# The gate's third group in every third wide part: evicted and added by VectorE instead of by ScalarE and GpSimd

### What is the reference?

```python
def dequant(q, s, g=128):             # one scale for each output row and each 128 inputs
    O, In = q.shape
    return (q.reshape(O, In // g, g).astype(s.dtype) * s[:, :, None]).reshape(O, In)

def _L0_ffn_ref(x, gate_q, gate_s, up_q, up_s, down_q, down_s):
    Wg, Wu, Wd = dequant(gate_q, gate_s), dequant(up_q, up_s), dequant(down_q, down_s)
    gate_score = jax.nn.silu(jnp.einsum('bsh,ih->bsi', x, Wg))       # i: 1792 rows
    intermediate = gate_score * jnp.einsum('bsh,ih->bsi', x, Wu)
    return jnp.einsum('bsi,hi->bsh', intermediate, Wd)
```

### What was edited?

In the wide parts 4, 7, 10 and 13 (`serial`), the gate's group 2 is no longer evicted by ScalarE into `f_b` and added by GpSimd; VectorE scales and adds it to `f_g` at its eviction, between groups 1 and 3. Silu then waits for VectorE's group 3 instead of for GpSimd's sum. The other twelve parts keep their instructions. The waits' counts follow from the lists of evictions.

```diff
-ACT_EVICTS = [(0, 0), (0, 2), (1, 0)]
-DVE_EVICTS = [(0, 1), (0, 3), (1, 1), (1, 2), (1, 3)]
+def serial(p):
+    return 3 < p < NP - 1 and p % 3 == 1
+
+def act_evicts(p):
+    return [(0, 0), (1, 0)] if serial(p) else [(0, 0), (0, 2), (1, 0)]
+
+def dve_evicts(p):
+    return [(0, 1), (0, 2), (0, 3), (1, 1), (1, 2), (1, 3)] if serial(p) else [(0, 1), (0, 3), (1, 1), (1, 2), (1, 3)]
+
+def act_count(p, m, k):
+    return sum(len(act_evicts(x)) for x in range(p)) + act_evicts(p).index((m, k)) + 1
+def dve_count(p, m, k):
+    return sum(len(dve_evicts(x)) for x in range(p)) + dve_evicts(p).index((m, k)) + 1
+def added_gates(p):
+    return sum(not serial(x) for x in range(p))
...
             def silu(p):
-                act.wait_ge(g_sum, p + 1)
+                if serial(p):
+                    act.wait_ge(dve_evict, dve_count(p, 0, 3))
+                else:
+                    act.wait_ge(g_sum, added_gates(p + 1))
...
-                evict(p, 0, 2)
+                if not serial(p):
+                    evict(p, 0, 2)
...
             for p in range(NP):
                 if p > 0:
                     product(p - 1)
-                add_gate(p)
+                if not serial(p):
+                    add_gate(p)
...
                 dve.wait_ge(lv_mm, group(p, m, k))
-                dve.wait_ge(act_evict, p * len(ACT_EVICTS) + (3 if m == 1 else 1))
-                n = p * len(DVE_EVICTS) + DVE_EVICTS.index((m, k))
+                dve.wait_ge(act_evict, act_count(p, m, 0))
                 if k > 1:
-                    dve.wait_ge(dve_evict, n)
+                    dve.wait_ge(dve_evict, dve_count(p, m, k) - 1)
...
+                if serial(p):
+                    evict(p, 0, 2)
                 evict(p, 0, 3)
```

More of the change, by code:

```diff
@@ L241, in wait_evicted @@
         def wait_evicted(eng, p, m, k):
-            if (m, k) in ACT_EVICTS:
-                eng.wait_ge(act_evict, p * len(ACT_EVICTS) + ACT_EVICTS.index((m, k)) + 1)
+            if (m, k) in act_evicts(p):
+                eng.wait_ge(act_evict, act_count(p, m, k))
             else:
-                eng.wait_ge(dve_evict, p * len(DVE_EVICTS) + DVE_EVICTS.index((m, k)) + 1)
+                eng.wait_ge(dve_evict, dve_count(p, m, k))
         def scale_of(p, m, k):
@@ L953, in evict @@
                 else:
-                    wait(act, g_sum, p)
+                    wait(act, g_sum, added_gates(p))
                     out_ = f_b[:, 0:width(p)]
@@ L996, in evict_down @@
                     n = down_count(i, d, batches, added_by_pool) - 1
-                    act.wait_ge(g_sum, NP)
+                    act.wait_ge(g_sum, added_gates(NP))
                     act.wait_ge(h_done_ffn, NP)
@@ L1142, in add_gate @@
                 w = slice(0, width(p))
-                pool.wait_ge(act_evict, p * len(ACT_EVICTS) + 2)
-                pool.wait_ge(dve_evict, p * len(DVE_EVICTS) + 2)
+                pool.wait_ge(act_evict, act_count(p, 0, 2))
+                pool.wait_ge(dve_evict, dve_count(p, 0, 3))
                 nc.gpsimd.tensor_tensor(f_g[:, p % 2, w], f_g[:, p % 2, w], f_b[:, w], ALU.add).then_inc(g_sum, 1)
@@ L1150, in product @@
                 pool.wait_ge(g_silu, p + 1)
-                pool.wait_ge(dve_evict, (p + 1) * len(DVE_EVICTS))
+                pool.wait_ge(dve_evict, dve_count(p, 1, KT - 1))
                 nc.gpsimd.tensor_tensor(f_u[:, p % 2, w], f_u[:, p % 2, w], f_th[:, w], ALU.mult).then_inc(h_done_ffn, 1)
```

### Where does the old version spend its time?

One profiled execution on the slowest core, in us unless ns is written; L12 is line 12 of the kernel. 1 busy time (PEld: TensorE's weight loads), 2 busy tenths in 40 slices (PEclk: granted clock), 3 DMA queues, 4 the chain that ended last, 5 costly groups with the idle time before them and its releaser, 6 DMA issues.

```text
span 1071.6 us, 17432 instructions
## 1 busy us (share of the span) xinstructions
PE 1024.5 (96%) x5576; PEld 836.7 (78%) x5576; DVE 847.7 (79%) x1328; ACT 673.9 (63%) x1269; POOL 725.7 (68%) x681
## 2 busy tenths in 40 slices
PE   5899999999999999999999999999999878999994
PEld 4678888888888888888888888888888756777883
DVE  6878777778787777777777878786878998888887
ACT  3766665757575667666756566665755545778653
POOL 5257666676676757675757685758574675899986
PEclk9999999999999999999999999999999988999998
DMA  6142325332433343324432433333223330222222
GB/s 246 60 118 74 101 59 133 80 89 66 122 89 80 69 119 90 79 76 116 99 86 68 134 97 77 85 104 98 71 59 89 96 95 9 73 77 71 67 60 79
DMA packets 114074, 95.35 MB, mean 89 GB/s; under 512 B 5313, under 2 KB 95553, under 8 KB 112961
## 3 DMA queue, kind: packets, MB, share of 16 engines
q1 hardware_dynamic: 113984, 94.24, 31.7%
HBM read 91.60 MB, written 2.62 MB: 88 GB/s over the span
## 4 chain that ended last, share of the span: by engine, by line
PE 84%; DVE 8%; POOL 4%; issue 2%; ACT 1%; DMA 1%; SPq 0%; DVEq 0%; POOLq 0%; ACTq 0%
PE pair L511 19%; PE pair L513 19%; PE pair L512 18%; PE pair L627 6%; PE pair L702 5%; PE pair L703 5%; PE pair L635 4%; PE pair L644 4%; POOL xin L1176 3%; PE pair L611 2%; PE pair L607 1%; DVE ln_st L1197 1%; DVE acc L1230 1%; POOL d_acc L1176 1%; PE pair L582 1%
## 5 line engine op out<-in xcount | busy, mean ns | idle before, releaser
L511 PE MATMUL pair<-xT_hi,w_hi 128*128 128x512 f32 x640 | 256.5, 401 | 3.6 <-DVE xc L1251 2.1
L1230 DVE SCALAR_TENSOR_TENSOR acc<-pair,par,acc 128x511 f32<-128x511 f32 (+2 forms) x288 | 215.3, 748 | 46.4 <-ACT acc L802 38.4
L513 PE MATMUL pair<-xT_hi,w_lo 128*128 128x512 f32 x640 | 250.6, 392 | 0.0
L512 PE MATMUL pair<-xT_lo,w_hi 128*128 128x512 f32 x640 | 249.7, 390 | 0.0
L1094 POOL TENSOR_TENSOR zbuf<-ybuf,gate 128x512 f32<-128x512 f32 x64 | 82.9, 1296 | 114.4 <-DVE ybuf L1390 106.7
L836 ACT ACTIVATE cumb<-cumb,tab 128x128 f32<-128x128 f32 x512 | 156.0, 391 | 0.0
L1108 POOL TENSOR_TENSOR z_lo<-zbuf,z_hi 128x512 fp32r<-128x512 f32 x64 | 82.7, 1292 | 97.5 <-ACT z_hi L912 97.5
L511 PEld LDWEIGHTS pair<-xT_hi,w_hi 128*128 128x128 f32 x640 | 120.6, 188 | 27.6 <-issue 4.7
L513 PEld LDWEIGHTS pair<-xT_hi,w_lo 128*128 128x128 f32 x640 | 120.5, 188 | 26.5
L512 PEld LDWEIGHTS pair<-xT_lo,w_hi 128*128 128x128 f32 x640 | 120.9, 189 | 23.6
L814 ACT ACTIVATE pair<-acc 128x512 f32<-128x512 f32 x93 | 54.9, 590 | 91.3 <-DVE acc L1230 91.3
(11 more groups left out here) (156 smaller groups left out, 2267.8 us busy)
## 6 DMA issues: line engine op xcount, KB each, us to landing
cumb<-cum_dram SPq DMA_DIRECT2D x64, 512.0 KB, 5.5
w_raw<-in_win SPq DMA_DIRECT2D x72, 256.0 KB, 3.0
ecum<-ecum_dram SPq DMA_DIRECT2D x96, 128.0 KB, 3.5
wo_raw<-in_wo SPq DMA_DIRECT2D x8, 1024.0 KB, 9.5
f_q<-in_gu_q SPq DMA_DIRECT2D x14, 512.0 KB, 3.4
f_q<-in_dn_q SPq DMA_DIRECT2D x14, 256.0 KB, 2.6
oacc<-in_x SPq DMA_DIRECT2D x8, 256.0 KB, 5.5
xin<-in_x SPq DMA_DIRECT2D x8, 256.0 KB, 4.1
```

The costliest lines, as they stand in the source:

```text
L511: nc.tensor.matmul(o, l_hi, r_hi, start=first, stop=False)
L512: nc.tensor.matmul(o, l_hi, r_lo, start=False, stop=False)
L513: return nc.tensor.matmul(o, l_lo, r_hi, start=False, stop=final)
L1230: last = nc.vector.scalar_tensor_tensor(out=acc[:, k % 2, d:L], in0=bank[BANKS[n]][:, 0:L - d], scalar=par[:, u // NB, p0 + TAPS - 1 - d:p ...
```

### How long did it take before?

| | |
|---|---|
| time, median of 3 | 1072.92 us |
| the profiled execution | 1073.37 us, its span 1071.6 us |
| TensorE (PE) | busy 1024.5 us, 96% of the span |
| VectorE (DVE) | busy 847.7 us, 79% |
| GpSimd (POOL) | busy 725.7 us, 68% |
| ScalarE (ACT) | busy 673.9 us, 63% |
| gate and up (first to last matmul of L702) | 886.3 to 1000.2 us |

### What was predicted before the run?

The prediction took a ring of waits through TensorE, ScalarE and VectorE to bound the wide parts. Delays of 0.44 + 3 x 0.53 = 2.0 us, all reaching the end, gave 1075.0 us, range 1073.9 to 1075.9 us.

### Faster or slower?

Run time stayed within half a per cent, up by 0.23%.

The changed kernel takes 1074.95 us (median of 20 runs, 1073.48 to 1076.10), the kernel before beside it 1072.22 us (median of 20, 1071.11 to 1073.39). The ratio is 1.0023 with a 95% interval of 1.0016 to 1.0029: slower by 2.5 us (1.7 to 3.1); the two medians themselves lie 2.7 us apart. The profiled execution took 1074.48 us, with a span of 1072.4 us.

What follows compares the result with a forecast made beforehand.

Steps and rivals of the forecast that it cites:

- the ring: Wide parts: waits through TensorE, ScalarE and VectorE together set the pace, no engine alone; TensorE idles 0.40 us, VectorE 0.81 us.
- VectorE's gap of 0.8 us: VectorE's idle of 0.81 us in each wide part, waiting for ScalarE's eviction of up's group 0; the third gate eviction fills it.
- the rest: Changed parts: three gate evictions take 4.03 us against 3.50 us before (3.59 in part 4), delaying up by 0.53 us (0.44).
- the sum: Delay over the four changed wide parts: 0.44 + 3 x 0.53 = 2.0 us, all of it reaching the end.
- strongest way to the other side: Following parts win back 0.53 us each as ScalarE and GpSimd are freed, ending at about 1073.0 us; within 0.2%: 0.48.
- the relief: One ScalarE eviction and one GpSimd sum fewer in each of four wide parts; both have slack there and give nothing.
- the whole delay: All 2.0 us reach the end: GpSimd's last product starts as VectorE's last up eviction ends, with its down-projection sums behind.

### Why was the prediction right?

The change makes the kernel slower by 2.5 us (ratio 1.0023, 1.0016 to 1.0029), and the cause is VectorE's time ahead of the up evictions: the traces place 1.92 us of it there, in the wide parts of gate and up, of which 4, 7, 10 and 13 are changed. The forecast was 1075.0 us, slower by 2.0 us, with the same chance (0.48) for a change within 0.2% and for a loss beyond it; the median is 1074.95 us, and the interval holds 0.2%, so between these two the runs do not decide. That the time was hit to 0.05 us is luck: the forecast started from 1072.92 us, the kernel before took 1072.22 us beside the changed one, and the difference was 2.5 us instead of 2.0.

**What sets the pace.** The forecast named a ring: TensorE waits for VectorE's last up eviction, then ends up's group 0, ScalarE evicts that, VectorE sums up's groups 1 to 3, and TensorE is freed again. The ring is read from these waits (before, in each wide part, TensorE sat idle 0.40 us for VectorE, and VectorE 0.81 us for ScalarE); no run shortened one of its links. What lies beside it is shown. With ScalarE's eviction and GpSimd's sum of group 2 taken out of 11 parts and nothing put in their place, GpSimd did 26.0 us less, ScalarE 12.1 us less, and the time stayed (ratio 0.9996, 0.9987 to 1.0005) with parts of 7.54 us. GpSimd was busy 92% of that stretch before (85.8 of the 93 us from 912 to 1005 us) and still lay beside what bounds it.

TensorE reads busy for all of it (93.00 of 93 us), though the ends of its matmuls are modelled in the profile; that it sets the pace by itself is the rival that no run tested. These two of its rows before lie 18 matmuls apart:

```profile
931.13 0.39 PE L703 MATMUL pair<-xT_lo,f_hi 128*128 128x512 f32 x1
935.22 0.39 PE L703 MATMUL pair<-xT_lo,f_hi 128*128 128x512 f32 x1
```

So where TensorE waited for nothing, its matmuls started 0.227 us apart, and the 32 of a wide part would need an estimated 7.3 us of the 7.55. By this estimate TensorE is close behind the ring, and a shorter ring could win some 0.3 us a part at most. That VectorE's work within its gap cost nothing, and work beyond it the whole rest, fits the ring.

**What of VectorE's added time is paid.** The forecast let the third gate eviction fill VectorE's gap of 0.8 us and charged the rest, 0.53 us a part and 0.44 us in part 4. The traces show up's start 4.03 us behind the gate's instead of 3.50 us, and a changed part of 8.05 us instead of 7.55 us. From part 4 to part 15 this makes 1.92 us where the sum said 2.0. The gap itself is shown by the third eviction at half its width in 11 parts: it just fits, and the kernel took 0.3 us more (-0.5 to 1.3), where half the cost of full width would have been 2.7 us.

**That nothing comes back.** The forecast's strongest way to the other side was that the following parts win the loss back through the engines that were freed. They do not: the part behind a changed one again lasts 7.5 us, and with 11 changed parts the stretch grew by 5.44 us, 0.50 us a part (the kernel: 4.8 us, 3.2 to 6.4). With VectorE's time added alone, and ScalarE and GpSimd left as before, 11 parts lost 4.4 us by the timeline, 0.40 us each for an operation that held VectorE 0.1 us less (the kernel: 4.2 us, 2.7 to 5.6). So the relief was worth nothing that these runs can tell from zero.

**The end.** The forecast sent the whole delay through GpSimd's last product to the end. In the profiled executions two single gaps come in that it did not have. VectorE's third up eviction of part 15 started late, behind an idle of 0.49 us:

```profile
1000.21 2.70 DVE L1501 SCALAR_TENSOR_TENSOR f_u<-pair,f_sc,f_u 128x1024 f32<-128x1024 f32 x2 [0.84 <-ACT f_u L982]
1003.40 1.28 DVE L1501 SCALAR_TENSOR_TENSOR f_u<-pair,f_sc,f_u 128x1024 f32<-128x1024 f32 x1 [0.49 <-DVE f_u L1501]
```

Before, the three ran together in 4.12 us there (999.36 us); this adds 0.39 us to the way from part 15's gate to the end of its up (8.01 us, before 7.62). From there to the end of the span it took 67.72 us, before 68.12 us, so 0.40 us came back. Most of it lies at one of GpSimd's sums of the down projection, which started behind an idle of 0.44 us before and of 0.14 us after:

```profile
1049.11 1.30 POOL L1176 TENSOR_TENSOR xin<-xin,f_th 128x512 f32<-128x512 f32 x1 [0.44 <-POOL xin L1176]
```

```profile
1049.98 1.29 POOL L1207 TENSOR_TENSOR xin<-xin,f_th 128x512 f32<-128x512 f32 x1
```

The forecast had neither gap; here they happen to cancel, and the traces' local difference is 1.92 + 0.39 - 0.40 = 1.9 us. Why those gaps sit where they do was not tried. The measured 2.5 us is 0.6 us above the traces' 1.9 us; the interval begins at 1.7 us, so whether there is anything more to it is open.

### What carries over to other kernels?

Work that moves onto an engine with a gap in a ring is free up to the gap and paid in full beyond it: compare the length of what is added, its wait for the operation before it included, with the idle time in that place of the ring, and not with the engine's idle share of the program. Work that was taken from an engine beside the ring was worth nothing here, though that engine was busy nine tenths of the stretch. Multiply what is left over by the number of turns; a ring without slack hands it on to the end.

### What did the runs show of the hardware?

Chained evictions hold VectorE longer than separate ones. These pieces of the chain of waits after (start us, us on the chain, what) are the evictions of part 4; the third, at 914.44 us, is on the chain for only a part of its length:

```profile
911.61 1.28 DVE f_g L1501
913.02 1.29 DVE f_g L1501
914.44 0.73 DVE f_g L1501
...
915.64 1.28 DVE f_u L1501
917.04 1.30 DVE f_u L1501
918.46 1.29 DVE f_u L1501
```

An eviction that adds to what the one before it has just written, and waits for it, starts 1.40 to 1.42 us behind it. Up's first, which adds to another buffer, starts 1.20 us behind the gate's third (914.44 to 915.64). So 0.2 us of each chained step is the wait for the eviction before it, not the work. How it divides is open: in the run in which VectorE read group 3's pair a second time, that operation waited for the eviction before it too, but did not read what that one wrote, and started 1.31 us behind it (928.92 to 930.23 us). The Trainium skill, "VectorE: DVE Perf Modes", section "The DRAIN you can't avoid", reports eight copies that took the same time with a semaphore after each as with one after the last. The evictions here, which wait for each other and add to one buffer, differ from those copies by 0.2 us a step. By the same page of the Trainium skill, section "The TRN2 errata — SBUF-src ops pay a fixed extra latency per instruction", a VectorE operation of 1024 columns from PSUM, at one column a cycle, takes (120 + 1024) / 0.96 GHz = 1.19 us, an estimate from the page. The traces give 1.28 us for the length of one eviction, above it, and 1.20 us between unchained starts.

By the times between the starts, six evictions at 1.20 us would make an estimated 7.2 us, less than the 7.55 us of an unchanged part: the four chained steps of a changed part, with 0.2 us of waiting in each, hold more than the 0.50 us that it loses. An order that puts other evictions between them was not tried; the groups' order on TensorE and the hold on the PSUM pairs stand against it.
